# Split state projection, side-by-side down projection and later expert weights in a five-stage model

### What does this kernel compute?

```
# token stage: 4 sequences of 512 tokens, D=256, INNER=512, N=64, 4 layers
x = tok_emb[tokens] + pos_emb
for l in range(4):
    x_in, x_gate = split(x @ W_in[l].T)
    u = silu(depthwise_conv4(x_in) + cb[l])
    Bu = u @ W_B[l].T
    h_t = 0.95 * h_(t-1) + 0.05 * Bu_t            # along the sequence
    y = (hs @ W_C[l].T + D_vec[l] * u) * silu(x_gate)
    x = layernorm(y @ W_out[l].T + x) * g[l] + b[l]
h = x
h = h + selective_scan(norm(h))                   # scan stage, not touched
h = h + slot_experts_with_attention(norm(h))      # slot stage
h = h + gated_convolution_mlp(norm(h))            # convolution stage
# expert stage: 8 experts, 2 chosen per token, hidden size 704
w, idx = top_k(softmax(x @ Wg.T), 2); w = w / w.sum()
h = h + sum over chosen e of w_e * ((silu(x @ W1[e].T) * (x @ W3[e].T)) @ W2[e].T)
```

### What was edited?

In the token stage the weights of the projection to states and u are split in high and low parts. High and low weights lie side by side, so a product with the high part of u fills 128 output rows instead of 64, and a second one with the low part of u adds to the first 64; the scan works on 128 rows and the weights that read the states are loaded twice. ScalarE writes the high part of u in a second silu, GpSimd the low part. The first input projection is issued ahead of the output projection. The input weights are split in halves. In the expert stage the down projection takes the high and low weights side by side as 512 columns, carries the low part of the last 64 hidden rows in the other half of their chunk, and ScalarE and VectorE add the two halves of the result. The third expert's weights are loaded after the second tile's rows have come. The slot and convolution stages get unused products and the convolution stage halved weights.

```diff
 # token stage, TensorE
+                    at(pe, u_low, MI * n - 1)
...
+                    for k in range(MI - 1):
+                        pe.matmul(bank[PB][:, :], w_b_parts[:, k, :], u_parts[:, 0, k, :], start=(k == 0), stop=False)
                     for k in range(MI):
-                        mm = pe.matmul(bank[PB][0:N, :], w_b[:, k, :], u[:, (s + 1) % 2, k, :], start=(k == 0), stop=(k == MI - 1))
-                    mm.then_inc(bu_psum, 1)
+                        if k == MI - 1:
+                            at(pe, u_low, MI * n)
+                        pe.matmul(bank[PB][0:N, :], w_b_parts[:, k, 0:N], u_parts[:, 1, k, :], start=False, stop=False)
+                    pe.matmul(bank[PB][:, :], w_b_parts[:, MI - 1, :], u_parts[:, 0, MI - 1, :], start=False, stop=True).then_inc(bu_psum, 1)
...
+                if new:
+                    at(pe, xT_ready, n + 1)
+                    if s == 0:
+                        at(pe, w_in_low_set, l * 2 + 1)
+                    project(0)
                 if old:
...
                 if new:
...
+                    for m in range(1, MI):
+                        if s == 0 and m == 2:
+                            at(pe, w_in_low_set, l * 2 + 2)
+                        project(m)
 # ScalarE
                     act.activation(u[:, s % 2, m, :], acc[:, m % 2, :], ACT.Silu).then_inc(u_ready, 1)
+                    if m == 0:
+
+                        at(act, bu_psum, n)
+                    act.activation(u_parts[:, 0, m, :], acc[:, m % 2, :], ACT.Silu).then_inc(u_high, 1)
 # GpSimd
+            def low_u(n, s, ms):
+
+                for m in ms:
+                    at(pool, u_high, n * MI + m + 1)
+                    at(pool, u_ready, n * MI + m + 1)
+                    at(pool, bu_psum, n)
+                    pool.tensor_tensor(u_parts[:, 1, m, :], u[:, s % 2, m, :], u_parts[:, 0, m, :], ALU.subtract).then_inc(u_low, 1)
...
+                if new:
+                    low_u(n, s, (0, 1, 2))
                 if mid:
-                    at(pool, e_high, n)
-                    pool.tensor_tensor(split[:, (s + 1) % 2, :].bitcast(F32R), split[:, (s + 1) % 2, :], high[:, (s + 1) % 2, :], ALU.subtract).then_inc(e_low, 1)
                     at(pool, o_psum, 2 * n - 4)
-                    gate(n - 1, s + 1, (0, 1))
+                    gate(n - 1, s + 1, (0,))
+                if new:
+                    low_u(n, s, (3,))
+                if mid:
+                    gate(n - 1, s + 1, (1,))
 # slot stage, TensorE
+                if b == B - 1:
+                    pe.wait_ge(cd_ready, 2 * B - 2)
+                    for _ in range(34):
+                        pe.matmul(bank[0][:, 0:P], ident[:, :], ident[:, :], start=True, stop=True)
 # convolution stage
-            sp.dma_start(w_in[:, :, :], a["s4_in"]).then_inc(in_loaded, 16)
+            for i in range(2):
+                sp.dma_start(half_of(w_in[:, :, :], i), half_of(a["s4_in"], i)).then_inc(in_loaded[i], 16)
...
+            for _ in range(14):
+                pe.matmul(bank[7][:, 0:P], ident[:, :], ident[:, :], start=True, stop=True)
...
+            act.preload_act_table(ACT.Silu)
 # expert stage
+                if e == 2:
+                    sp.wait_ge(x_gathered[1], 16)
                 need(sp, w_loaded, 32 * e)
...
-                for c, (c0, n) in enumerate(FC):
-                    mm = split_product(pe, bank[6][:, 0:D], (hT[0:n, 0, c, :], hT[0:n, 1, c, :]), w_parts(i, slice(0, n), W13 + c * D, W13 + (c + 1) * D), c == 0, c == len(FC) - 1)
+                for c in range(len(FC)):
+                    both = w[:, bass.ds(slot[i], 1), :, W13 + c * D:W13 + (c + 1) * D].rearrange("p o j c -> p (o j) c")
+                    mm = pe.matmul(bank[6][:, :].rearrange("p (j c) -> p j c", j=2), hT[:, 0, c, :], both, start=(c == 0), stop=(c == LAST))
+                    if c < LAST:
+                        high = w[:, bass.ds(slot[i], 1), 0, W13 + c * D:W13 + (c + 1) * D].rearrange("p o c -> p (o c)")
+                        pe.matmul(bank[6][:, 0:D], hT[:, 1, c, :], high, start=False, stop=False)
...
+            def low_y(i):
+                act.wait_ge(y_psum, i + 1)
+                need(act, y_ready, i)
+                act.activation(y_low[:, :], bank[6][:, D:2 * D], ACT.Copy, scale=xt[:, i % XR, D + 1:XW]).then_inc(y_low_ready, 1)
...
+                dve.tensor_tensor(hh[:, i % 2, F:F + HALF], s1[:, LAST * P:F], bank[2][:, LAST * P - q:F - q], ALU.mult).then_inc(hh_ready, 1)
...
-                dve.tensor_tensor(hT[0:F - 5 * P, 1, 5, :], bank[5][0:F - 5 * P, P:2 * P], hT[0:F - 5 * P, 0, 5, :], ALU.subtract).then_inc(hT_ready, 1)
+                dve.tensor_tensor(hT[HALF:P, 0, 5, :], bank[5][HALF:P, P:2 * P], hT[HALF:P, 0, 5, :], ALU.subtract).then_inc(hT_ready, 1)
...
-                dve.tensor_scalar(yt[:, i % YR, :], bank[6][:, 0:D], xt[:, i % XR, D + 1:XW], None, ALU.mult).then_inc(y_ready, 1)
+                dve.scalar_tensor_tensor(yt[:, i % YR, :], bank[6][:, 0:D], xt[:, i % XR, D + 1:XW], y_low[:, :], ALU.mult, ALU.add).then_inc(y_ready, 1)
```

More of the change, by code:

```diff
@@ L76, in token_stage @@
             sem(n) for n in ("w_in_loaded", "w_b_loaded", "w_c_loaded", "w_out_loaded", "ln_loaded", "par_loaded"))
-        w_in_split, taps_set, d_set, decay_set, w_c_scaled = (sem(n) for n in ("w_in_split", "taps_set", "d_set", "decay_set", "w_c_scaled"))
+        w_in_high_set, w_in_low_set, taps_set, d_set, decay_set, w_b_split = (sem(n) for n in ("w_in_high_set", "w_in_low_set", "taps_set", "d_set", "decay_set", "w_b_split"))
         w_c_split, hs_made, hs_high = sem("w_c_split"), sem("hs_made"), sem("hs_high")
@@ L139, in _ @@
                 load_expert(l - 1, 3, n - 1)
-                at(sp, w_in_split, l * 2)
+                at(sp, w_in_low_set, l * 2)
                 sp.dma_start(w_in[:, :, :], a["W_inT"][l]).then_inc(w_in_loaded, 16)
-                at(sp, w_c_scaled, l)
-                sp.dma_start(w_c[:, :], a["W_CT"][l]).then_inc(w_c_loaded, 16)
+                at(sp, w_c_split, l * 2)
+                for i in range(2):
+                    sp.dma_start(w_c[i * N:(i + 1) * N, :], a["W_CT"][l]).then_inc(w_c_loaded, 16)
                 store_high(l - 1, 3, n - 1)
@@ L198, in step, with project @@
                 if mid:
-                    at(pe, u_ready, MI * n)
+                    at(pe, u_low, MI * n - 1)
                     at(pe, hs_ready, n - 1)
                     if s == 1:
-                        pe.wait_ge(w_b_loaded, l * 16 + 16)
+                        at(pe, w_b_split, l * 2 + 2)
+                    for k in range(MI - 1):
+                        pe.matmul(bank[PB][:, :], w_b_parts[:, k, :], u_parts[:, 0, k, :], start=(k == 0), stop=False)
                     for k in range(MI):
-                        mm = pe.matmul(bank[PB][0:N, :], w_b[:, k, :], u[:, (s + 1) % 2, k, :], start=(k == 0), stop=(k == MI - 1))
-                    mm.then_inc(bu_psum, 1)
+                        if k == MI - 1:
+                            at(pe, u_low, MI * n)
+                        pe.matmul(bank[PB][0:N, :], w_b_parts[:, k, 0:N], u_parts[:, 1, k, :], start=False, stop=False)
+                    pe.matmul(bank[PB][:, :], w_b_parts[:, MI - 1, :], u_parts[:, 0, MI - 1, :], start=False, stop=True).then_inc(bu_psum, 1)
+                def project(m):
+                    at(pe, p_conv, n * MI + m - 1)
+                    for k in range(KD):
+                        mm = split_product(pe, bank[PP[m % 2]][:, :], w_parts(k, m * P), x_parts(s, k), k == 0, k == KD - 1)
+                    mm.then_inc(p_psum, 1)
+                    at(pe, g_ready, n * MI + m)
+                    for k in range(KD):
+                        mm = split_product(pe, bank[PG][:, :], w_parts(k, INNER + m * P), x_parts(s, k), k == 0, k == KD - 1)
+                    mm.then_inc(g_psum, 1)
+                if new:
[3 more added lines that the diff above has]
+                    project(0)
                 if old:
                     at(pe, yg_ready, MI * (n - 1))
-                    if new:
-                        at(pe, xT_ready, n + 1)
-                    else:
+                    if not new:
                         at(pe, z_ready, 2 * n - 4)
@@ L255, in step, with high_w_in @@
                     return
-                def split_w_in():
+                def high_w_in(i):
                     act.wait_ge(w_in_loaded, l * 16 + 16)
                     at(act, g_psum, n * MI)
-                    act.activation(w_in_high[:, :, :], w_in[:, :, :], ACT.Copy).then_inc(w_in_split, 1)
-                if isinstance(l, int) and s == 0:
-                    split_w_in()
+                    act.activation(half_of(w_in_high, i), half_of(w_in, i), ACT.Copy).then_inc(w_in_high_set, 1)
+                if s == 0:
+                    high_w_in(0)
+                    if isinstance(l, int):
+                        high_w_in(1)
                 at(act, xT_psum, n + 1)
@@ L267, in step @@
```

(67 more changed lines are left out.)

86 lines of the change are left out of this document (41 added, 45 removed).

### What did one profiled run look like?

One profiled execution on the slowest core, in us unless ns is written; L12 is line 12 of the kernel. 1 busy time (PEld: TensorE's weight loads), 2 busy tenths in 40 slices (PEclk: granted clock), 3 DMA queues, 4 the chain that ended last, 5 costly groups with the idle time before them and its releaser, 6 DMA issues. The chain is left out here.

```text
span 1853.8 us, 25820 instructions
## 1 busy us (share of the span) xinstructions
PE 1592.6 (86%) x8430; PEld 1212.9 (65%) x8430; DVE 1168.2 (63%) x2126; ACT 815.8 (44%) x1359; POOL 695.0 (37%) x574
## 2 busy tenths in 40 slices
PE   5999999997788687698788898785999887999997
PEld 3777677675566575577666653264777666888886
DVE  4788788876688998998999540054445443333343
ACT  4444444441479869669875121112222221232231
POOL 6344343444155755665776200000002223324332
PEclk9999999998988899898999998887999998999998
DMA  5433433341100000000000719903911038464221
GB/s 182 170 125 132 173 132 151 129 152 52 37 1 1 2 1 1 2 1 1 2 1 2 289 50 422 386 0 114 300 57 35 32 139 328 134 225 140 35 38 24
DMA packets 58937, 194.43 MB, mean 105 GB/s; under 512 B 9488, under 2 KB 36496, under 8 KB 41648
## 3 DMA queue, kind: packets, MB, share of 16 engines
q1 hardware_dynamic: 49024, 176.30, 25.7%
q0 software_dynamic: 9792, 16.60, 4.3%
HBM read 127.69 MB, written 65.18 MB: 104 GB/s over the span
## 5 line engine op out<-in xcount | busy, mean ns | idle before, releaser
L987 DVE TENSOR_TENSOR_SCAN s_hs<-s_dA,bank 128x512 f32<-128x512 f32 x256 | 302.1, 1207 | 17.6 <-PE bank L677 6.8
L666 PE MATMUL bank<-ident,s_w 128*128 128x128 f32 x1024 | 173.6, 297 | 50.3 <-DVE s_hs L987 36.4
L677 PE MATMUL bank<-ident,s_hs 128*128 128x128 f32 x1024 | 172.4, 296 | 45.3 <-DVE s_hs L987 27.6
L1117 POOL TENSOR_TENSOR s_w<-s_dtxT,s_bc 128x512 f32<-128x512 f32 x128 | 133.0, 1040 | 155.0 <-PE bank L666 151.5
L677 PEld LDWEIGHTS bank<-ident,s_hs 128*128 128x128 f32 x1024 | 131.4, 153 | 78.0 <-DVE s_hs L987 42.3
L825 ACT ACTIVATE s_dA<-s_dt,s_neg_a 128x512 f32<-128x512 f32 x256 | 172.9, 712 | 8.6 <-DVE s_hs L987 8.6
L666 PEld LDWEIGHTS bank<-ident,s_w 128*128 128x128 f32 x1024 | 128.4, 153 | 73.0 <-DVE s_hs L987 43.6
L39 PE MATMUL bank<-s_w,s_xT 128*128 x702 | 171.5, 389 | 2.6 <-DVE s_hh L2424 1.3
L39 PE MATMUL bank<-xT,w_in_high 128*128 128x512 f32 x512 | 165.8, 399 | 2.9 <-DVE xT L343 2.0
L1126 POOL TENSOR_TENSOR s_y<-s_y,s_part 128x512 f32<-128x512 f32 x118 | 151.8, 1287 | 30.1 <-ACT s_part L837 29.7
L408 DVE SCALAR_TENSOR_TENSOR acc<-bank,taps,acc 128x511 f32<-128x511 f32 (+2 forms) x192 | 143.2, 746 | 26.6 <-ACT acc L297 22.0
(11 more groups left out here) (364 smaller groups left out, 3027.0 us busy)
## 6 DMA issues: line engine op xcount, KB each, us to landing
s_w<-expert_parts SPq DMA_DIRECT2D x16, 2176.0 KB, 11.7
s_W<-in_s_W SPq DMA_DIRECT2D x32, 1024.0 KB, 16.1
expert_rows<-s_pad SPq DMA_DIRECT2D x8, 2193.0 KB, 23.0
expert_low<-in_s_w SPq DMA_DIRECT2D x16, 1088.0 KB, 5.0
expert_parts<-expert_high SPq DMA_DIRECT2D x16, 1088.0 KB, 4.0
expert_parts<-expert_low SPq DMA_DIRECT2D x16, 1088.0 KB, 4.0
s_Wg<-in_s_Wg SPq DMA_DIRECT2D x16, 1024.0 KB, 18.4
w_in<-in_W_inT SPq DMA_DIRECT2D x4, 1024.0 KB, 7.4
```

The lines of the kernel that those rows point to most:

```text
L666: mm = pe.transpose(input_bank(g, c)[:, t * P:(t + 1) * P], w[:, g % 2, t, c * P:(c + 1) * P], ident[:, :])
L677: mm = pe.transpose(state_bank(g, t)[:, c * P:(c + 1) * P], hs[:, g % 2, c, t * P:(t + 1) * P], ident[:, :])
L987: dve.tensor_tensor_scan(hs[:, g % 2, c, :], dA[:, (g * MI + c) % AHEAD, :], input_bank(g, c)[:, :], 0.0, ALU.mult, ALU.add).then_inc(hs_r ...
L1117: pool.tensor_tensor(w[:, g % 2, t, :], dtxT[:, b % 2, t, :], bc[:, b % 2, t, g % S:g % S + 1].broadcast_to([P, INNER]), ALU.mult).then_in ...
```

### How long did it take before?

| what | value |
|---|---|
| time, median of 3 | 1848.66 us |
| profiled execution, its time and span | 1855.56 us, 1853.8 us |
| TensorE matmul, VectorE, ScalarE, GpSimd busy | 1592.6, 1168.2, 815.8, 695.0 us |
| 150 to 270 us (token stage): TensorE, VectorE, ScalarE, GpSimd busy of 120 us | 116.30, 98.19, 55.09, 52.74 us |
| one ScalarE silu writing u, 128x512, 150 to 390 us | 0.625 us |
| 1250 to 1300 us (convolution stage starts): TensorE busy of 50 us, granted clock | 29.99 us, 0.73 |
| 1600 to 1700 us (expert stage): TensorE busy of 100 us, granted clock | 99.99 us, 1.00 |
| 1700 to 1800 us (expert stage): TensorE busy of 100 us, granted clock | 99.90 us, 1.00 |
| 1500 to 1800 us: TensorE idle before turning gathered rows (L2289), put down to the gather | 6.9 us |

### What happened to the run time?

New time over old: 0.9746, so faster.

The kernel after takes 1804.4 us, the median of 4 runs (1803.24 to 1810.8), against 1849.47 us (4 runs, 1848.58 to 1858.19) for the kernel before in the same comparison: a ratio of 0.9746, 95% interval 0.9714 to 0.9777, or 45 us less. The forecast was 1803 us.

The account below looks back on a forecast made before the run. TensorE was taken to bound the token and expert stages. Expert tiles 17, held-back load 4, token stage 19 and convolution start 5 sum to 45 us less, about 1803 us; range 1783 to 1826 us, 8 times in 10.

Parts of the forecast that it names:

- The expert tiles: Expert stage down projection: six 512-wide and five 256-wide products replace 18 narrow ones, 0.45 us less per tile, about 17 us.
- The held-back third expert: Expert stage: gating the third expert's load gives back about 4 of 6.9 us that turning of rows waits for gathered rows.
- The token stage: Token stage: 1.83 us less TensorE work plus 0.87 us filled waiting minus 1.5 us new waiting, times 16 about 19 us.
- filled waiting: Token stage: output projection waits 7.8 us in nine steps for GpSimd's gated rows, 0.87 us each; first projection fills it.
- new waiting: Token stage: added GpSimd and ScalarE operations before the last part of u and the gates cost about 1.5 us per step.
- The danger named in the forecast: Token stage: longer ScalarE and GpSimd chain adds 5 us waiting per step, 80 us in 16; kernel about 1860 us; slower 0.03.
- The next bound: Token stage: VectorE, 82% busy, limits it next.
- The convolution stage: Convolution stage's start: halved weights, an early function table and filler products gain some 5 us, an estimate.

### Why was the prediction right?

The main cause of the 45 us is in two stages. In the expert stage the side-by-side down projection shortens each of 39 tiles from 7.25 to 6.70 us. Put alone into the kernel before, it took the stage from 341.9 to 320.6 us and the kernel to 1831.5 us, where the kernel before took 1855.4 us on the same chip. The token stage takes 19.9 us less, and nearly all of that comes without the split of the projection to states: with that projection still in FP32 and the rest of the change kept, the stage took 457.1 us, 18.3 less than the 475.4 of before. Of these, 6.3 us came from the first input projection ahead of the output projection when that was tried alone; the other 12 came with the halved input weights and GpSimd's new order. The split, which saves TensorE 1.8 us in every step, was worth 1.6 us of the stage on top.

That the forecast of 1803 us is within 2 us of the 1804.4 is in part luck. The terms missed in both directions, and the stages add up to 51.3 us in the profiles where the medians differ by 45.

- **The expert tiles: right.** The forecast put six wide products at 0.227 us and five narrow ones at 0.14, 0.45 us less per tile, 17 us in all. Measured were 0.55 us per tile and 20.7 us between the first and the last weighed tile. The mechanism held and the term was a little small. TensorE was the bound before (99.9 of 100 us busy) and after (99.67), and the added work of ScalarE and VectorE cost nothing that shows.
- **The held-back third expert: right.** About 4 of the 6.9 us of waiting for gathered rows were forecast. The wait fell to 3.7 us, and with the held load taken out again it was 8.0 us. This is 3 to 4 us at the start of one stage, too small to show in the time of the kernel (1806.35 against 1804.4 us).
- **The token stage: the sum right, its terms not.** The forecast was 1.83 us less TensorE work and 0.87 us of filled waiting per step, less 1.5 us of new waiting: 19 us in 16 steps, where 19.9 were measured. Taken apart, the order and what goes with it gave 18.3 us (14 forecast), and the split gave 1.6 net of 29.3 (5 forecast). The one was 4 us better and the other 4 us worse, and the two misses cancelled.
- **Where the filled waiting came from was not seen in full.** The forecast spread 0.87 us evenly over all steps and had the first input projection alone fill it. It is the wait of the output projection for the gated rows, the products that GpSimd makes. In truth an ordinary step of the kernel before waited 0.3 us and one that starts a layer 2.7, and the last output projection of the stage 8.69 us. The first input projection ahead of the output projection, tried alone, gave 6.3 us of the stage. In the other 12 us the traces show two parts. Three layer starts fell from 27.47 to 25.83 us, 4.9 us in all: with the order alone TensorE waits there 1.6 us for the low part of the whole input weights, and with halves it does not wait. The stretch from the last turn to the end fell from 73.1 to 67.4 us, 5.7 us: the last wait went from 8.91 to 4.21 us once GpSimd's 4.8 us split of an expert's weights no longer stood right ahead of the last gates. The halves and the move were not tried apart, and smaller edits came with them.
- **The new waiting.** It was forecast at 1.5 us in every step, from the longer chain through ScalarE and GpSimd. In the kernel after, an ordinary step waits 0.3 to 0.65 us for VectorE's gate input (what GpSimd multiplies by the gate) and about 0.3 us for the gates, and is 1.06 us shorter than with the FP32 projection. The first wait comes from the second silu: ScalarE has no gap left between the input projections, so the last convolution, and the gate input behind it, start late. A layer start waits 1.67 us for the turned rows of the new sequence: ahead of them VectorE makes the low part of the first half of the input weights, late behind ScalarE's silus, in 2.28 us instead of the 1.47 it takes with the FP32 projection. It is 1.17 us longer and not shorter. The second step takes 25.1 and not 20.5 us, as a copy on VectorE was held up (last section); no term of the forecast had that.
- **The danger named in the forecast was real, its size was not reached by waiting alone.** It said that the longer chain through ScalarE and GpSimd might add 5 us per step and make the kernel slower, about 1860 us. With the first input projection put back behind the output projection TensorE waited 3 us in each step, 4.9 at layer starts; the token stage took 512.2 us and the kernel 1869.2 us (1855.4 us before, on the same chip). An undisturbed step took 27.5 us against 26.15 before, so the waiting alone makes a loss; the rest came with a lower clock, and 8 us from a late tile of the expert stage. The split without the order is a loss, and the change without the split nearly the whole gain.
- **The next bound.** The forecast named VectorE, and TensorE does now wait for it, but by late starts: from 150 to 270 us VectorE is busy 105.30 of 120 us and TensorE still 114.16.
- **The convolution stage: the term was about twice too large.** 5 us were forecast, its span shrank by 2.7. The forecast's figures of its start, 30.0 of 50 us busy at a granted clock of 0.73, were taken from a window that begins 25 us ahead of the stage. In the stage's own first 50 us TensorE was busy 38.4 us at 0.83 before and is busy 43.9 us at 0.93 after, filler products among them. Halves, table and filler products were not tried apart. Across the profiles this stage took 236.1 to 237.8 us with the old code and 232.5 to 234.5 with the new. The filler products of the slot stage brought nothing that shows.
- **The scan stage was in no term.** It shrank by 3.8 us with its code untouched (last section).

### What carries over to other kernels?

When an engine is nearly full, ask of each operation taken off it what it will wait for instead: here 29 us of TensorE work gone brought 1.6 us, because the work that replaced it sat on the chain that feeds the next matmul. Look for independent work to put in front of the wait: it gave 6 us by itself, and without it the longer chain turned the gain into a loss. Then look at where the waits stand: most of this one stood at layer starts and at the end of the stage, and smaller pieces of weight and another order on GpSimd went with 10.6 us less there. In a stage where the engine is truly the bound and the extra work lies on engines with slack, as in the expert tiles, fewer and wider products pay in full.

### What did the hardware show that was not expected?

**A copy of four columns took 4.5 us.** In the second step of the kernel after, VectorE, then GpSimd:

```profile
38.38 1.29 DVE L369 TENSOR_TENSOR xT<-bank,xT 128x512 fp32r<-128x512 f32 x2 [1.70 <-ACT xT L283]
39.59 4.52 DVE L380 COPY d_vec<-par 128x4 f32<-128x4 f32 x1
44.03 1.21 DVE L385 TENSOR_TENSOR_SCAN hs<-decay,bank 128x512 f32<-128x512 f32 x1
```

```profile
39.20 4.88 POOL L502 TENSOR_TENSOR expert_low<-expert_low,expert_high 128x2176 fp32r<-128x2176 f32 x1
```

The copy ends at 44.11 us, 0.03 us behind GpSimd's subtraction (44.08), and the scan behind it is late by as much: the second step takes 25.1 us instead of 20.5. In the four kernels that have the split projection to states this copy takes 4.48 to 4.52 us, in the other four 0.16 to 0.37. It takes 0.16 us when GpSimd is at no such work, and each of the three later ones of the kernel after, 0.28 to 0.30 us, ends 0.02 to 0.03 us behind a gate of GpSimd. The subtraction xT, which has one operand in the accumulator banks, runs beside GpSimd work at its usual pace, two in 1.29 us. The Trainium skill says in "SBUF — State Buffer", section "SBUF: two separate sides", that VectorE and GpSimd share a pair of ports under an exclusive lock held for the whole instruction, whichever starts first, where VectorE's instruction is in a two-port mode or has two inputs in SBUF; it counts FP32 copies from SBUF to SBUF among the first. The trace agrees: GpSimd's subtraction began 0.39 us ahead of the copy, which took 4.5 us instead of 0.16. Moving the copy was not tried.

**An untouched stage got 3.8 us shorter.** In the scan stage of the kernel before, VectorE stands idle once for nothing that the profile shows, before a scan in the middle; the row is from its waits of 770 to 780 us:

```profile
DVE s_hs L987 <- issue: 2.8, 1, 2.8
```

From the start of the 128th scan to that of the 129th it is 4.5 to 4.7 us in the kernel before, with the down projection alone and with the order alone, and 2.0 to 2.3 us in the five kernels that have the new token stage or a variant of it. So 2.6 us of the 3.8 hang on what code stands ahead of the stage, not on its work. Why that is stays open; no run isolated it.

**More waiting went with a lower clock.** In the kernel with the first projection put back, TensorE waited 3 us per step, and the clock was granted at 1.2 GHz for 63.3 us of the token stage, against 16.1 us in the kernel after and 22.3 in the kernel before; its steps went from 27.5 us to between 29 and 31 us. The old token stage shows it on a small scale. TensorE waits about 2.7 us in each layer start there. The one of three behind which the clock fell to 1.2 GHz for a stretch took 30.3 us in the kernel before, the other two 28.6; in the kernel with the down projection alone, whose token stage is the same, it fell in all three, and they took 30.1 to 30.3. That the waiting brought the lower clock was not isolated.
